# Windowed attention in a two-branch block: a bordered image, v halves side by side in the array's columns, v stored once, shorter convolution taps, unrolled attention loops

### What is the reference?

```python
B, C0, H, W = (4, 64, 128, 128); C = 2 * C0; HEADS = 8; BH = 4; SS = 4

def _lepe_attn(q, k, v, cw, cbias, H_sp, W_sp):
    ...
    qw = to_win(q) * scale
    kw = to_win(k)
    ...
    lepe = jax.lax.conv_general_dilated(vwin, cw, (1, 1), 'SAME', feature_group_count=cb)
    lepe = lepe + cbias[None, :, None, None]
    ...
    attn = jax.nn.softmax(jnp.einsum('whnd,whmd->whnm', qw, kw), axis=-1)
    o = jnp.einsum('whnm,whmd->whnd', attn, vw) + lepe
    ...

h = t @ w_embed
img = _ln(h, g1, b1)
qkv = (img @ w_qkv).reshape(b, H * W, 3, C).transpose(2, 0, 1, 3)
x1 = _lepe_attn(q[..., :half], k[..., :half], v[..., :half], conv_w0, conv_b0, H, SS)
x2 = _lepe_attn(q[..., half:], k[..., half:], v[..., half:], conv_w1, conv_b1, SS, W)
att = jnp.concatenate([x1, x2], axis=2) @ w_proj + b_proj
h = h + att
m = _ln(h, g2, b2)
m = jax.nn.gelu(m @ w_fc1 + b_fc1, approximate=False) @ w_fc2 + b_fc2
h = h + m
y = h @ w_out
```

### What was edited?

The image in SBUF gets rows of 130 elements with a border of zeros, which GpSimd writes once per image. The v of both halves is read with its neighbours from the bordered image (66 x 4 positions each), and the two matmuls write to different columns of the array (tile_position 0 and 64), with 64 columns of weights each. ScalarE copies the result once; the transposes and the convolution both read that tile. Taps to the left and right neighbour work on three of four columns. In branch 1 the positions of a window are taken in the order of branch 0 (four short positions innermost). The loops over the images and the slots of the attention stage become straight code on all engines.

```diff
@@ def pipeline
-    for s in range(-3, 1):
-        body(Slot(b, 0, s, False))
-    with eng.Fori(0, 7) as it:
-        for k in range(1, 5):
-            body(Slot(b, it, k, True))
-    for s in range(29, 33):
-        body(Slot(b, 0, s, False))
-    with eng.Fori(0, 7) as it:
-        for k in range(1, 5):
-            body(Slot(b, it, NW + k, True))
-    for s in range(61, 65):
+    for s in range(-3, NBR * NW + 1):
         body(Slot(b, 0, s, False))
@@ views
+        img = imgT[:, :].rearrange("p (r s) -> p r s", s=ROW)
+        def window_view(win, lo, n):
             if win.branch == 0:
+                return img[:, 1 + lo:1 + lo + n, bass.ds(win.w * SS + 1, SS)]
+            return img[:, bass.ds(win.w * SS + 1, SS), 1 + lo:1 + lo + n].rearrange("p y x -> p x y")
@@ every engine
-            with pe.Fori(0, B) as b:
+            for b in range(B):
@@ TensorE
-                        pe.matmul(X0, wqk[:, t.P.branch, :], qk_view(t.P), start=True, stop=True) \
+                        pe.matmul(X0, wqk[:, t.P.branch, :], window_view(t.P, 0, H), start=True, stop=True) \
...
                             for a in range(2):
-                                mm = pe.matmul(vt_psum(t.P, a), wv[:, t.P.branch, HB * (1 - a):HB * (1 - a) + P], half_view(t.P, a),
-                                               start=(a == 0), stop=(a == 1), skip_group_check=True)
+                                mm = pe.matmul(X1[HB * a:HB * a + HB, 0:VH], wv[:, t.P.branch, :], window_view(t.P, 64 * a - 1, 66),
+                                               start=True, stop=True, tile_position=(0, HB * a),
+                                               skip_group_check=True)
@@ ScalarE
-                            act.copy(own, inner)
-                            act.copy(padded, made).then_inc(s_vte, 1)
+                            act.copy(vT[:, :], X1[:, 0:VH]).then_inc(s_vte, 1)
@@ GpSimd
+                pool.memset(imgT[:, 0:ROW - 1], 0.0)
+                pool.memset(imgT[:, ROW - 1:IMG - 1].rearrange("p (r s) -> p r s", s=ROW)[:, :, 0:2], 0.0)
+                pool.memset(imgT[:, IMG - ROW + 1:IMG], 0.0)
...
+                TAPS = [(0, 0)] + [(along, across) for across in (-1, 1) for along in range(3)] + [(1, 0), (2, 0)]
...
+                        along, across = TAPS[n]
+                        lo, hi = max(0, -across), SS - max(0, across)
...
-                        pool.tensor_scalar(grid(cv_tmp[n % 2][:, :]), tap(n), cw[:, br, n:n + 1], 0.0,
+                        pool.tensor_scalar(grid(cv_tmp[n % 2][:, :])[:, :, cut], src, wgt, 0.0,
...
-                            pool.tensor_tensor(cv_acc[:, :], cv_acc[:, :], cv_tmp[(n - 1) % 2][:, :], ALU.add) \
+                            pool.tensor_tensor(acc[:, :, cut], acc[:, :, cut], grid(cv_tmp[(n - 1) % 2][:, :])[:, :, cut],
+                                               ALU.add).then_inc(s_cvc, 1)
```

More of the change, by code:

```diff
@@ L39 @@
 NP = NW // 2
+ROW = W + 2
+IMG = (H + 2) * ROW
+VH = 66 * SS
 class Window:
@@ L136, in sem @@
             return ctx.enter_context(nc.semaphore(name))
-        imgT = sb("imgT", [P, TOK])
+        imgT = sb("imgT", [P, IMG])
         att = sb("att", [P, TOK])
@@ L144, in build @@
         o_sb = sb("o_sb", [P, WT])
-        vT = [sb("vT0", [P, 66, 6]), sb("vT1", [P, 6, 66])]
-        v_own = sb("v_own", [P, 256])
+        vT = sb("vT", [P, VH])
         cv_acc = sb("cv_acc", [P, 256])
@@ L150, in build @@
         wqk = sb("wqk", [P, NBR, P])
-        wv = sb("wv", [P, NBR, 3 * HB])
+        wv = sb("wv", [P, NBR, HB])
         ident = sb("ident", [P, P])
@@ L310, in start_up @@
                     eng.sem_inc(s, start)
-        def qk_view(win):
+        img = imgT[:, :].rearrange("p (r s) -> p r s", s=ROW)
+        def window_view(win, lo, n):
             if win.branch == 0:
[L315 to L328, removed]
+                return img[:, 1 + lo:1 + lo + n, bass.ds(win.w * SS + 1, SS)]
+            return img[:, bass.ds(win.w * SS + 1, SS), 1 + lo:1 + lo + n].rearrange("p y x -> p x y")
         def att_view(win, a):
@@ L334, in att_view, with grid @@
                 return rows.rearrange("p (h m c) -> p h m c", m=NW, c=SS)[:, 64 * a:64 * a + 64, win.w, :]
-            return rows[:, bass.ds(win.w * WT, WT)].rearrange("p (y c) -> p y c", y=SS)[:, :, 64 * a:64 * a + 64]
-        def in_window(ap, win):
-            return ap.rearrange("p (y c) -> p y c", y=64 if win.branch == 0 else SS)
+            return rows[:, bass.ds(win.w * WT, WT)].rearrange("p (y c) -> p c y", y=SS)[:, 64 * a:64 * a + 64, :]
+        def grid(ap):
+            return ap.rearrange("p (y c) -> p y c", c=SS)
         @block.sync
@@ L366, in _ @@
                 load(wqk[:, br, HB:P], w_qkv[:, C + HB * br:C + HB * br + HB])
-                load(wv[:, br, HB:2 * HB], w_qkv[:, 2 * C + HB * br:2 * C + HB * br + HB])
+                load(wv[:, br, :], w_qkv[:, 2 * C + HB * br:2 * C + HB * br + HB])
                 for a in range(2):
@@ L392, in _ @@
             phase_end(sp, 1)
-            with sp.Fori(0, B) as b:
+            for b in range(B):
                 with sp.Fori(0, NW // 8) as it:
@@ L603, in slot @@
                             for i in range(2):
-                                mm = pe.transpose(X2[:, P * i:P * i + P], v_own[:, P * i:P * i + P], ident[:, :])
+                                mm = pe.transpose(X2[:, P * i:P * i + P], vT[:, SS + P * i:SS + P * i + P], ident[:, :])
                             mm.then_inc(s_vk, 1)
@@ L752, in _ @@
             phase_end(act, 1)
-            with act.Fori(0, B) as b:
+            for b in range(B):
                 def a_step(cur, nxt):
@@ L766, in a_step @@
                         act.wait_ge(a_tr, b * NW + cur.i + 3)
-                        act.activation(imgT[:, bass.ds(cur.i * WT, WT)], TB[cur.k % 2], ACT.Identity,
+                        act.activation(img[:, bass.ds(cur.i * SS + 1, SS), 1:1 + W],
+                                       TB[cur.k % 2].rearrange("p (y m) -> p y m", y=SS), ACT.Identity,
                                        bias=B1, scale=G1).then_inc(a_ev, 1)
@@ L886, in _ @@
             start_up(dve, DVE_OWNS)
-            for tile in (wv, wemb, vT[0], vT[1], vaug):
+            for tile in (wemb, vaug):
                 shape = tile.shape
@@ L890, in _ @@
             dve.memset(O, 0.0).then_inc(s_dz, 1)
-            dve.wait_ge(s_dz, 6)
+            dve.wait_ge(s_dz, 3)
             dve.memset(vaug[:, :, :, :, D:D + 1], 1.0)
@@ L917, in _ @@
             phase_end(dve, 1)
-            with dve.Fori(0, B) as b:
+            for b in range(B):
                 def a_step(cur, nxt):
@@ L962, in slot @@
                                     att_view(t.F, a),
-                                    in_window(X1[0:HB, 256 * a:256 * a + 256], t.F),
-                                    in_window(cv_out[HB * a:HB * a + HB, t.F.q, :], t.F), ALU.add)
+                                    grid(X1[0:HB, 256 * a:256 * a + 256]),
+                                    grid(cv_out[HB * a:HB * a + HB, t.F.q, :]), ALU.add)
                             ins.then_inc(s_att, 1)
@@ L1154, in _ @@
             phase_end(pool, 1)
-            with pool.Fori(0, B) as b:
+            for b in range(B):
+                pool.memset(imgT[:, 0:ROW - 1], 0.0)
+                pool.memset(imgT[:, ROW - 1:IMG - 1].rearrange("p (r s) -> p r s", s=ROW)[:, :, 0:2], 0.0)
+                pool.memset(imgT[:, IMG - ROW + 1:IMG], 0.0)
                 def a_step(cur, nxt):
@@ L1175, in slot, with tap @@
                     br = t.P.branch
+                    base = CVS * t.nP
                     pool.wait_ge(s_vte, t.nP + 2)
[L1177 to L1186, removed]
                     pool.wait_ge(s_cv, t.nP + 1)
                     settle(pool)
-                    pool.tensor_scalar(grid(cv_acc[:, :]), tap(0), cw[:, br, 0:1], cb[:, br:br + 1],
-                                       ALU.mult, ALU.add).then_inc(s_cvc, 1)
+                    def tap(n):
+                        along, across = TAPS[n]
+                        lo, hi = max(0, -across), SS - max(0, across)
+                        at = along * 3 + across + 1 if br == 0 else (across + 1) * 3 + along
+                        return (grid(vT[:, :])[:, along:along + 64, lo + across:hi + across],
+                                slice(lo, hi), cw[:, br, at:at + 1])
+                    acc = grid(cv_acc[:, :])
+                    src, cut, wgt = tap(0)
+                    pool.tensor_scalar(acc, src, wgt, cb[:, br:br + 1], ALU.mult, ALU.add).then_inc(s_cvc, 1)
                     for n in range(1, 9):
@@ L1194, in slot @@
                             settle(pool)
-                        pool.tensor_scalar(grid(cv_tmp[n % 2][:, :]), tap(n), cw[:, br, n:n + 1], 0.0,
+                        src, cut, wgt = tap(n)
+                        pool.tensor_scalar(grid(cv_tmp[n % 2][:, :])[:, :, cut], src, wgt, 0.0,
```

(5 more changed lines are left out.)

### What did one profiled run look like?

How to read it: one execution, slowest core, us unless ns; L and a number is a source line. 1 busy time by engine, 2 the same in 40 slices (tenths; PEclk the granted TensorE clock), 3 DMA queues, 4 the chain that set the end, 5 groups by cost and what they waited for, 6 DMA issues and landing times. The chain is left out here.

```text
span 6429.6 us, 131127 instructions
## 1 busy us (share of the span) xinstructions
PE 5842.6 (91%) x28078; PEld 2443.0 (38%) x28078; DVE 4656.8 (72%) x11512; ACT 3912.2 (61%) x8470; POOL 3591.7 (56%) x6286
## 2 busy tenths in 40 slices
PE   0799999897999999987999998979999999889888
PEld 0433333344333333334333333443333333344443
DVE  4688888554788887446888885548888874467776
ACT  6677777535577777336777775355777773355554
POOL 4766666314766665117666663147666651156666
PEclk9899999999999999998999999999999999988898
DMA  7111111111111111111111111111111111111111
GB/s 221 39 37 37 37 36 35 37 48 35 39 36 37 37 36 30 49 40 38 37 37 37 36 35 37 46 37 38 36 37 37 36 30 49 48 37 40 46 45 32
DMA packets 385764, 276.09 MB, mean 43 GB/s; under 512 B 88208, under 2 KB 352208, under 8 KB 385488
## 3 DMA queue, kind: packets, MB, share of 16 engines
q1 hardware_dynamic: 385488, 273.12, 17.7%
HBM read 86.17 MB, written 50.33 MB: 21 GB/s over the span
## 5 line engine op out<-in xcount | busy, mean ns | idle before, releaser
L936 DVE TENSOR_REDUCE mx<-ps 128x1 f32<-128x512 f32 x4096 | 2681.2, 686 | 535.2 <-PE ps L541 504.9
L777 ACT ACTIVATE work<-ps 128x512 f32<-128x512 f32 x4096 | 2261.6, 599 | 759.8 <-PE ps L549 759.5
L541 PE MATMUL ps<-work 96*128 96x512 f16 x4096 | 1580.6, 387 | 61.3 <-DVE mx L936 41.3
L549 PE MATMUL ps<-work 98*128 98x512 f16 x4096 | 1563.4, 383 | 11.8 <-ACT work L777 8.2
L1200 POOL TENSOR_TENSOR cv_acc<-cv_acc,cv_tmp 128x256 f32<-128x256 f32 x1792 | 1304.1, 728 | 0.0
L1195 POOL TENSOR_SCALAR cv_tmp<-vT,cw 128x256 f32<-128x256 f32 x2048 | 985.0, 484 | 316.3 <-POOL cv_acc L1200 316.3
L560 PE MATMUL ps<-work,vaug 128*20 128x512 f32 x8192 | 1080.6, 599 | 3.8 <-ACT work L777 3.8
L549 PEld LDWEIGHTS ps<-work 98*128 98x128 f16 x4096 | 396.4, 97 | 1198.3 <-ACT work L777 733.2
L825 ACT ACTIVATE work<-ps,cols 128x512 f32<-128x512 f32 x512 | 352.0, 687 | 762.4 <-PE ps L628 762.4
L1139 POOL TENSOR_TENSOR lnr<-mv,konst 128x4 f32<-128x4 f32 (+1 forms) x320 | 64.4, 201 | 1291.3 <-DVE mv L907 1259.2
L541 PEld LDWEIGHTS ps<-work 96*128 96x128 f16 x4096 | 400.6, 98 | 700.4 <-DVE mx L936 476.7
(11 more groups left out here) (123 smaller groups left out, 7034.8 us busy)
## 6 DMA issues: line engine op xcount, KB each, us to landing
work<-parts SPq DMA_DIRECT2D x4096, 32.0 KB, 2.0
work<-in_x SPq DMA_DIRECT2D x32, 512.0 KB, 5.3
xn_scratch<-work SPq DMA_DIRECT2D x32, 512.0 KB, 4.1
work<-xn_scratch SPq DMA_DIRECT2D x128, 128.0 KB, 2.6
imgT<-xn_scratch SPq DMA_DIRECT2D x128, 128.0 KB, 2.8
imgT<-in_x SPq DMA_DIRECT2D x128, 128.0 KB, 2.7
x_scratch<-imgT SPq DMA_DIRECT2D x128, 128.0 KB, 2.3
att<-x_scratch SPq DMA_DIRECT2D x32, 512.0 KB, 4.2
```

The lines of the kernel that those rows point to most:

```text
L541: pe.matmul(SM[k % 2], qcat[0:MAXROW, t.M.q, j, P * i:P * i + P], kcat[0:MAXROW, t.M.q, j, :], start=True, stop=True).then_inc(s_sm, 1)
L549: pe.matmul(ST[u % 2], kcat[0:MAXROW + 2, t.T.q, j, P * i:P * i + P], qcat[0:MAXROW + 2, t.T.q, j, :], start=True, stop=True).then_inc(s_s ...
L777: act.activation(probs[:, u % 8, :], ST[u % 2], ACT.Exp).then_inc(s_exp, 1)
L936: dve.tensor_reduce(mx[:, t.M.q % 2, k:k + 1], SM[k % 2], AX.X, ALU.max, negate=True) \
```

### How fast was the old version?

| | before |
|---|---|
| median of 3 runs | 6440.44 us (6415.03 to 6442.17) |
| the profiled execution | 6431.46 us, span 6429.6 us |
| TensorE (PE) busy | 5842.6 us, 91% |
| VectorE (DVE) busy | 4656.8 us, 72% |
| ScalarE (ACT) busy | 3912.2 us, 61% |
| GpSimd (POOL) busy | 3591.7 us, 56% |
| instructions | 131127 |

### Faster or slower?

New time over old: 1.024, so slower.

The changed kernel takes 6587.97 us (median of 4 runs, 6584.11 to 6591.64) against 6437.82 us of the kernel before (6415.03 to 6442.17): a ratio of 1.024, with a 95% interval from 1.0215 to 1.0266. It is 150 us slower, where 145 us less was forecast.

What follows compares the result with a forecast made beforehand. The prediction took TensorE, its matmuls back to back, to set the pace in the attention stage. 6440 - 100 (v projection) - 40 (loops removed) gave 6300 us; it named 6295 us as likeliest, range 6210 to 6370 us.

Steps and rivals of the forecast that it cites:

- The prediction's sum, 6440 - 100 - 40: Whole kernel: 6440 us less 100 us for v projection and 40 us for loop removal in attention, giving 6300 us.
- The strongest way named to the other side: Attention stage: fetching unrolled code stalls TensorE 0.8 us a slot, 205 us, ending at 6505 us; chance of slower 0.06.
- the few us of its zeros: Image border: writing its zeros was claimed to cost a few us.
- v side by side: Attention stage, v projection: halves overlap in separate array columns, 0.89 to some 0.50 us, 0.39 us a slot, 100 us.
- Straight code: Attention stage: register arithmetic for waits and the loop's turn vanish, 0.15 us a slot, 40 us; other stages hardly change.
- Off the path: Attention stage: shorter taps and ScalarE's single copy gain nothing, as GpSimd waits about 3.5 us a slot for v.

### Why was the prediction wrong?

**The main cause of the measured outcome is the new order of positions in branch 1.** With that order undone and the rest of the change kept, but for a second, packed copy of v in branch 1, the kernel takes 6372.5 us instead of 6587.97 us. So the order costs 215 us, and without it the change would have been 0.9% faster than the kernel before. 166 us of the 215 are TensorE's reads: with the image read by rows and the new order made on the write side to PSUM, the kernel takes 6421.88 us. The q and k projection reads single 4-byte elements 520 bytes apart and takes 1.74 us, where it takes 0.86 us in runs of four that start on a multiple of 16 bytes or in long runs. The other 49 us come from VectorE's addition that stores the attention output, 606 instead of 419 ns, which makes TensorE wait 0.57 instead of 0.18 us for a row maximum in most slots of branch 1. The slots show it: with the image read by rows they last 14.23 us while the addition still works on branch 0, and 14.99 us once it works on branch 1. With the order undone they last 14.26 and then 14.51 us.

**The step that failed.** The prediction's sum, 6440 - 100 - 40, priced only what the change removes and took the reads of the image for unchanged: it put them at nothing, and the single elements of branch 1 cost 166 us. It had no term for the new pattern, though the diff turned runs of 64 contiguous elements into single ones. It had none for the addition's new pattern either. The strongest way named to the other side was another one, late fetch of straight code, and it did not come: the kernel before, written out and nothing else, takes 6352.93 us, 79 us less than before.

**A second term that was missing: where a run of four starts.** With the border of one element and rows of 520 bytes, every run of four in branch 0 starts 4 or 12 bytes behind a multiple of 16 bytes, in turn from row to row. With the runs starting on a multiple of 16 bytes, rows of 132 elements and the same short runs, q and k fell from 1.13 to 0.86 us and v from 0.73 to 0.60 us, and the kernel from 6588 to 6541 us. The prediction counted the border as the few us of its zeros. The zeros themselves take 0.9 us per image (records of 0.21, 0.45 and 0.23 us).

**v side by side: right in kind, sized twice too large.** The prediction put the gain at 0.39 us a slot, 100 us. Where TensorE reads at its fast rate it is 0.20 us: with the aligned border, a slot of branch 0 takes 14.43 us with v in turn and 14.23 us side by side. v took 0.60 us, not 0.50, and the gap ahead of it grew by 0.10 us. For 256 slots that makes 51 us, an estimate, as in branch 1 it was not measured at that rate. Where single elements are read, side by side gained more, 0.65 us a slot, because v in turn takes 1.79 us there, and the whole step is worth 92 us in the aligned kernel (6632.52 against 6541.01 us). That is near the 100 us of the forecast by luck: half of the reads were twice as slow. With the runs as the change has them, v takes 0.73 us in branch 0 and 1.14 us in branch 1, against 0.89 us before; the 1.14 us are the price of the new order and not of the columns.

**Straight code: right in the attention stage, missed outside of it.** 40 us were forecast, 79 us measured. In the traces the attention stages of the four images shortened from 3699.7 to 3655.2 us, by 44.5 us, close to the forecast. The three stretches between them shortened by 10 us each (the first from 441.6 to 431.3 us), where the prediction had expected hardly a change. The source of the forecast was not the right one: it started from the waits for issue of the value matmuls' weight loads, about 0.34 us each. Those are as long in straight code, 34.2 us in 98 cases against 33.7 us in 97. What shows as gone is a wait of 0.35 us for issue ahead of q and k at the loop's turn, one slot in four, and 0.1 us in the q and k projection (0.95 to 0.86 us).

**Off the path: right.** Shorter taps and one copy of v brought nothing: with both in place, v in turn and the border aligned, a slot of branch 0 takes 14.43 us, and 14.41 us in the kernel before written out. GpSimd's wait for the next v, about 3.5 us a slot before, was 5.98 us in branch 1 of the changed kernel, where the slot is 1.4 us longer, and 4.4 us with the order undone.

**The account.** From 6432 us: straight code -79, v side by side -51, runs of four that start off a multiple of 16 bytes +47, order of branch 1 +215. That makes 6564 us against 6588 us; 24 us stay open in the medians. In the traces, the time from the first to the last copy of q and k in the first image closes better. It is 924.7 us before, 913.7 us written out, 968.6 us after, 927.0 us with the image read by rows, 913.4 us with the order undone, 954.7 us with the aligned border. From 913.7, order +55.2 (968.6 - 913.4), starts off a multiple of 16 bytes +13.9 (968.6 - 954.7), v -12.8 (64 slots of 0.20 us) give 970.0 us where 968.6 us was measured. As the term of the order is itself taken from the 968.6 us, this tests the other two terms: together they should give +1.1 us, and -0.3 us was measured (913.7 to 913.4). The open 24 us lie between the kernel before written out, 6352.93 us, and the changed kernel with the order undone, 6372.5 us, where the account expects 4 us less and not 20 us more. The profiled executions of these two took 6353.65 and 6355.61 us; the other three of the latter took 6370 to 6379 us. So the open 24 us may be scatter; that was not settled.

### What carries over to other kernels?

When a diff changes a layout, price every instruction that reads or writes it, above all those that it doesn't mean to change, by the innermost run and by where that run starts. Two layouts of the same f32 image, with rows of 130 and of 132 elements and the first position of each window off and on a multiple of 16 bytes, differed by 47 us here. If an order has to change, make it where the measurement shows it free: a matmul's output into PSUM took the permutation at no cost, while its moving operand paid double.

### What did the runs show of the hardware that was not expected?

- TensorE's moving operand, 512 columns of f32, as the duration of one record. Runs of 64 that start on a multiple of 16 bytes took 594 ns (the kernel before written out, branch 1). Runs that start 4 or 12 bytes behind one took 593 ns with 128 elements (the image read by rows) and 601 ns with 64 (the order undone). Runs of four took 593 ns on a multiple of 16 bytes and 726 ns 4 or 12 bytes behind one. Single elements 520 bytes apart took 1048 ns. Start to start, q and k took 0.86, 1.13 and 1.74 us in the last three. The Trainium skill, page "SBUF — State Buffer", section "Specifications (TRN2)", gives SBUF lines of 16 bytes, wants at least two hits in a line for full bandwidth and charges each step to a new line. The traces agree where an element is alone in its line: single elements doubled the time, and a run of four split as three and one cost 0.27 us on top of 0.86 us. A charge for the step to a new line by itself doesn't show in them: long runs change lines every four elements too and took the shortest time.
- The Trainium skill, page "PSUM — Partial Sum Buffer", section "Specifications (TRN2)", says that any pattern in PSUM that isn't contiguous slows matmuls significantly. For a matmul that writes f32 elements 16 bytes apart the trace doesn't agree: 593 ns a record, against 594 ns in the kernel before written out, where no single elements are written. Here the measurement decides.
- VectorE's addition of 64 x 256 f32 elements took 419 ns in runs of 64 and 412 ns in runs of four. It took 606 ns with single elements written 512 bytes apart and 623 ns with single elements read 16 bytes apart, from PSUM and SBUF at once.
- In a program with 64 slots and four images written out no loss to fetching shows: it was 79 us faster, with 3.29 and 2.70 MB of instructions moved by the two queues instead of 1.41 and 1.56 MB.
